# Routing a mixture of 32 experts by batches, layernorm by chunks at six stage borders, and row transposes between a block's halves

### What does this kernel compute?

```python
def _layernorm(x, axis=-1, eps=1e-05):
    m = jnp.mean(x, axis=axis, keepdims=True)
    v = jnp.var(x, axis=axis, keepdims=True)
    return (x - m) / jnp.sqrt(v + eps)

# mixture of 32 experts: idx are the 4 chosen experts of each token
fe = idx.reshape(-1)
oh = jax.nn.one_hot(fe, E, dtype=jnp.int32)
pos = (jnp.cumsum(oh, axis=0) * oh).sum(-1) - 1
keep = pos < cap
dest = jnp.where(keep, fe * cap + pos, E * cap)
...
x = x + _L0_attn_ref(_layernorm(x), ...)   # state space
x = x + _L0_ffn_ref(_layernorm(x), ...)    # 32 experts
x = x + _L1_attn_ref(_layernorm(x), ...)   # causal attention
x = x + _L1_ffn_ref(_layernorm(x), ...)    # 8 experts
x = x + _L2_attn_ref(_layernorm(x), ...)   # window attention
x = x + _L2_ffn_ref(_layernorm(x), ...)    # ternary
x = x + _L3_attn_ref(_layernorm(x), ...)   # trained at test time
x = x + _L3_ffn_ref(_layernorm(x), ...)    # 7 experts
```

### What was edited?

The routing, count and scatter of the 32 experts run in two halves of 8 tiles, one per batch of the state-space stage. Half 0 is normalised, routed and placed on VectorE while the state-space stage still finishes half 1; the second half adds the first one's counts (`base`). At the six borders after that, layernorm runs by chunks of 4 tiles: chunks 0 to 2 are normalised inside the stage before, chunk 3 at the head of the next one, and all PSUM copies of the transposed rows go to ScalarE. In the last stage the transposes of the next block, and their copy, move from behind the down projection to between the two halves of a block's up projection. Buffers move so that the early work finds free space. The diff, cut to its core:

```diff
     return dict(tp=4, fxv=2, fxa=2)
+class ChunkNorm:
+    def __init__(self, k, S, xn, free, shared=True):
+        self.k, self.S, self.xn, self.free, self.shared = k, S, xn, free, shared
+        rs = k.rs[k.turn % 2]
+        self.sd, self.rstd = rs[:, 0:NT], rs[:, NT:2 * NT]
+    def act(self, e, w, ready, chunks=range(4)):
+        w.wait_ge(self.k.g_const, 16)
+        for c in chunks:
+            h = slice(4 * c, 4 * c + 4)
+            w.wait_ge(ready, c + 1)
+            e.activation(self.sd[:, h], self.k.lnmv[:, h, 1], ACT.Sqrt, bias=self.k.c("eps")).then_inc(self.S.sd.sem, 1)
+    def tile(self, e, i):
+        k = self.k
+        return e.tensor_scalar(self.xn[:, i, :], k.X[:, i, :], k.lnmv[:, i, 0:1], self.rstd[:, i:i + 1], SUB, MUL)
+    def chunk_dve(self, e, w, c):
+        S, h = self.S, slice(4 * c, 4 * c + 4)
+        w.wait_ge(S.sd, c + 1)
+        e.reciprocal(self.rstd[:, h], self.sd[:, h]).then_inc(S.rstd.sem, 1)
+        w.wait_ge(S.rstd, c + 1)
+        w.all(self.free)
+        for i in range(4 * c, 4 * c + 4):
+            if i % 4 != 3 or not self.shared:
+                self.tile(e, i).then_inc(S.xnv.sem, 1)
+    def pool(self, e, w):
+        S = self.S
+        w.all(self.free)
+        for c in range(4):
+            w.wait_ge(S.rstd, c + 1)
+            self.tile(e, 4 * c + 3).then_inc(S.xnp.sem, 1)
+    def wait_rows(self, w, c):
+        if self.shared:
+            w.wait_ge(self.S.xnv, 3 * (c + 1))
...
+    def __init__(self, k, S, src, dst, banks, free):
+        self.k, self.S, self.src, self.dst, self.banks, self.free = k, S, src, dst, banks, free
+    def bank(self, c):
+        return self.k.b(self.banks[c % len(self.banks)])
+    def chunk_pe(self, e, w, wait_rows, c):
+        k, S, nb = self.k, self.S, len(self.banks)
+        w.wait_ge(k.g_const, 16)
+        w.all(self.free)
+        wait_rows(w, c)
+        w.wait_ge(S.fxa, c - nb + 1)
+        for j in range(4):
+            t = e.transpose(self.bank(c)[:, j * 128:(j + 1) * 128], self.src[:, 4 * c + j, :], k.c("ident"))
+        t.then_inc(S.tp.sem, 1)
+    def pe(self, e, w, wait_rows):
+        for c in range(4):
+            self.chunk_pe(e, w, wait_rows, c)
+    def chunk_act(self, e, w, c):
+        w.all(self.free)
+        w.wait_ge(self.S.tp, c + 1)
+        e.copy(self.dst[:, c * 512:(c + 1) * 512], self.bank(c)).then_inc(self.S.fxa.sem, 1)
...
@@ -605,7 +696,10 @@
             self.add_y(e, w, i)
             if n % 4 == 2:
                 self.add_y(e, w, i - 1)
+        self.after.turns_pe(e, w, 0)
+        self.after.logits_pe(e, w, 0)
         self.project_out(e, w, 1)
+        self.after.count_pe(e, w, 0)
     def norm_dve(self, e, w, b):
@@ -745,7 +839,10 @@
                 self.last_dve(e, w, 1)
             if i == 34:
                 self.out_dve(e, w, 0)
+        self.after.norm_dve(e, w, 0)
         self.gate_dve(e, w, 3)
+        self.after.route_dve(e, w, 0)
+        self.after.disp.dve(e, w, 0)
         self.out_dve(e, w, 1)
@@ -877,9 +974,13 @@
             if i == 10:
                 w.wait_ge(S.low, 2)
                 e.copy(self.bcs[64:96, 1, :], self.low[64:96, :]).then_inc(S.lw1.sem, 1)
+            if i == 40:
+                self.after.deviations_act(e, w, 0)
             if i == 20:
                 self.late_silu_z(e, w, 0)
                 self.late_silu_z(e, w, 1)
+        self.after.features_act(e, w, 0)
+        self.after.softmax_act(e, w, 0)
...
+    def __init__(self, k, A, S, idxf, kk, E, cap, banks, parts=1):
+        self.k, self.S, self.idxf, self.kk, self.E, self.cap, self.parts = k, S, idxf, kk, E, cap, parts
+        n, nt = NT * kk, NT // parts
+        self.n, self.nt = n // parts, nt
+        self.oh, self.m = A.take(nt * kk * E), A.take(nt * E // 2).bitcast(BF16)
+        self.a, self.b = (k.b(x)[:, 0:nt * E] for x in banks)
+        self.tp, self.cum, self.pos = A.take(nt * E), A.take(nt * E), A.take(nt * E)
...
@@ -959,50 +1065,56 @@
         else:
             t = e.tensor_copy(m, oh)
         t.then_inc(S.chosen.sem, 1)
-        w.wait_ge(S.cnt, 1)
-        w.mark(e.tensor_copy(tp.rearrange("p (e i) -> p e i", i=NT), self.b.rearrange("p (i e) -> p e i", e=E)))
-        w.own()
-        w.mark(e.tensor_tensor_scan(cum, k.c("resetmask")[:, 0:NT * E], tp, 0.0, MUL, ADD))
-        w.own()
+        w.wait_ge(S.cnt, h + 1)
+        w.mark(e.tensor_copy(tp.rearrange("p (e i) -> p e i", i=nt), self.b.rearrange("p (i e) -> p e i", e=E)))
+        w.own()
+        w.mark(e.tensor_tensor_scan(cum, k.c(f"resetmask{nt}")[:, 0:nt * E], tp, 0.0, MUL, ADD))
+        w.own()
+        if h + 1 < self.parts:
+            w.mark(e.tensor_copy(self.base, c3[:, :, nt - 1]))
+            w.own()
         w.mark(e.tensor_tensor(cum, cum, tp, SUB))
         w.own()
+        if h:
+            w.mark(e.tensor_tensor(c3, c3, self.base.unsqueeze(2).to_broadcast([128, E, nt]), ADD))
+            w.own()
         w.mark(e.tensor_tensor(pos.rearrange("p (i e) -> p i e", e=E), self.a.rearrange("p (i e) -> p i e", e=E),
-                               cum.rearrange("p (e i) -> p i e", i=NT), ADD))
+                               cum.rearrange("p (e i) -> p i e", i=nt), ADD))
...
+        w.mark(e.tensor_scalar(dw, keep, -1.0e6, 1.0e6, MUL, ADD))
+        w.own()
+        w.mark(e.tensor_tensor(dw, dw, dr, ADD))
+        w.own()
+        e.tensor_copy(iwi, dw).then_inc(S.iw.sem, 1)
+        e.tensor_copy(iri, dr).then_inc(S.ir.sem, 1)
...
@@ -1093,16 +1206,37 @@
             t = e.matmul(ov[row:row + wd, c * 128:(c + 1) * 128], self.hh[z][:, col:col + wd], self.w2[:, ex, :], start=True, stop=True, skip_group_check=True)
         t.then_inc(S.o.sem, 1)
+    def turns_pe(self, e, w, b):
+        k, S = self.k, self.S
+        w.wait_ge(k.g_const, 16)
+        w.wait_ge(self.before.S.scan, 63)
+        for c in (2 * b, 2 * b + 1):
+            w.wait_ge(S.xnv, 4 * c + 4)
+            w.wait_ge(S.fxa, c - 1)
+            for j in range(4):
+                t = e.transpose(k.b(c % 2)[:, j * 128:(j + 1) * 128], self.xn[:, 4 * c + j, :], k.c("ident"))
+            t.then_inc(S.tp.sem, 1)
+    def logits_pe(self, e, w, b):
+        k, S, E = self.k, self.S, self.E
+        w.wait_ge(self.before.S.scan, 64)
+        for i in range(8 * b, 8 * b + 8):
+            w.wait_ge(S.fxa, i // 4 + 1)
+            t = e.matmul(k.b(2)[:, i * E:(i + 1) * E], self.xnT[:, i * 128:(i + 1) * 128], k.s("wgT"), start=True, stop=True)
+        t.then_inc(S.lg.sem, 1)
+    def count_pe(self, e, w, b):
+        w.wait_ge(self.before.S.scan, 64)
+        w.wait_ge(self.before.S.hcv, 48)
+        self.disp.pe(e, w, b)
...
-        for i in range(NT):
-            self.f.wait(w, i // 4)
-            t = e.matmul(lg[:, i * E:(i + 1) * E], self.xnT[:, i * 128:(i + 1) * 128], k.s("wgT"), start=True, stop=True)
-        t.then_inc(S.lg.sem, 1)
-        self.disp.pe(e, w)
+        self.turns_pe(e, w, 1)
+        self.logits_pe(e, w, 1)
+        self.count_pe(e, w, 1)
         w.wait_ge(S.g_w, 16)
...
                 w.mark(t)
-            tile_stats(k, e, w, tiles, S.stats if c == 3 else None)
+            tile_stats(k, e, w, tiles, S.stats)
+            if c:
+                self.after.ln.chunk_dve(e, w, c - 1)
+    def deviations_act(self, e, w, b):
+        k, S = self.k, self.S
+        h = slice(8 * b, 8 * b + 8)
+        w.wait_ge(k.g_const, 16)
+        w.wait_ge(self.before.S.stats, 3 + b)
+        e.activation(self.sd[:, h], k.lnmv[:, h, 1], ACT.Sqrt, bias=k.c("eps")).then_inc(S.sd.sem, 1)
+    def features_act(self, e, w, b):
+        S = self.S
+        w.wait_ge(self.before.S.dB, 64)
+        for c in (2 * b, 2 * b + 1):
+            w.wait_ge(S.tp, c + 1)
+            e.copy(self.xnT[:, c * 512:(c + 1) * 512], self.k.b(c % 2)).then_inc(S.fxa.sem, 1)
+    def softmax_act(self, e, w, b):
+        S, h = self.S, slice(8 * b, 8 * b + 8)
+        w.wait_ge(S.shift, b + 1)
+        p = self.p[:, 256 * b:256 * b + 256]
+        e.activation(p, p, ACT.Exp).then_inc(S.probs.sem, 1)
+        w.wait_ge(S.xnv, 8 * b + 8)
+        w.all([(self.before.S.scan, 64), (self.before.S.hcv, 48), (self.before.S.hcp, 16)])
+        for q in range(1, 4):
+            e.copy(self.xq[q][:, h, 0:128], self.xn[:, h, :]).then_inc(S.xq.sem, 1)
     def xT_act(self, e, w, u):
...
-        self.ln.wait_rows(w, 3)
         w.wait_ge(S.ids, 4)
-        w.wait_ge(S.xq, 3)
-        self.disp.scatter(e, w, self.xe, self.xq, self.ROWS, [(k.zeroed, 624)], S.scat)
+        for b in range(2):
+            w.wait_ge(S.xnv, 8 * b + 8)
+            w.wait_ge(S.xq, 3 * b + 3)
+            self.disp.scatter(e, w, self.xe, self.xq, self.ROWS, [(k.zeroed, 624)], S.scat, b)
         for u in range(16):
             w.wait_ge(self.load[u % 4], 16 * (u // 4 + 1))
             for c in range(5):
@@ -1323,6 +1491,7 @@
...
-    def turn_dve(self, e, w, c):
-        w.wait_ge(self.S.tp, c + 1)
```

(102 more changed lines are left out.)

279 lines of the change are left out of this document (135 added, 144 removed).

### What does the profiler show before the change?

How to read it: one execution, slowest core, us unless ns; L and a number is a source line. 1 busy time by engine, 2 the same in 40 slices (tenths; PEclk the granted TensorE clock), 3 DMA queues, 4 the chain that set the end, 5 groups by cost and what they waited for, 6 DMA issues and landing times. The chain is left out here.

```text
span 1826.8 us, 24049 instructions
## 1 busy us (share of the span) xinstructions
PE 1311.7 (72%) x8892; PEld 792.3 (43%) x8892; DVE 1002.5 (55%) x1795; ACT 637.6 (35%) x1147; POOL 659.8 (36%) x635
## 2 busy tenths in 40 slices
PE   6467776320882668878697489759988989855997
PEld 2123333210551224344465234435565556655886
DVE  7899997720213688788332545375545554432334
ACT  3654232200341247677412235423333223222222
POOL 1388776067573510000031500133313420063432
PEclk9688998565896779899798789879999999877999
DMA  6266674011334222110011321060000000001112
GB/s 204 95 226 222 211 255 145 4 43 50 89 92 148 75 69 67 59 49 21 1 28 30 93 94 49 5 232 0 1 1 1 1 1 1 1 31 43 43 33 79
DMA packets 74023, 132.11 MB, mean 72 GB/s; under 512 B 12680, under 2 KB 38859, under 8 KB 73266
## 3 DMA queue, kind: packets, MB, share of 16 engines
q1 hardware_dynamic: 64978, 113.81, 18.9%
q0 software_dynamic: 8064, 14.28, 2.5%
q10 hardware_dynamic: 864, 2.49, 0.4%
HBM read 95.62 MB, written 37.21 MB: 73 GB/s over the span
## 5 line engine op out<-in xcount | busy, mean ns | idle before, releaser
L1646 DVE TENSOR_REDUCE sb_arena<-ps 128x2 f32<-128x1024 f32 (+2 forms) x192 | 211.1, 1131 | 55.8 <-PE ps L2149 30.2
L1893 ACT ACTIVATE sb_arena<-ps 128x512 f32<-128x512 f32 (+1 forms) x320 | 160.3, 554 | 65.5 <-PE ps L1946 61.9
L549 PE MATMUL ps<-sb_arena,sb_const 128*128 128x512 f32 x256 | 137.1, 682 | 28.7 <-DVE sb_arena L739 28.7
L733 DVE TENSOR_TENSOR_SCAN sb_arena<-ps,sb_arena 128x1024 f32<-128x1024 f32 x64 | 145.1, 2280 | 3.3 <-issue 3.2
L1573 PE MATMUL ps<-sb_arena 128*32 128x256 f32 (+3 forms) x1856 | 116.9, 360 | 0.4 <-ACT sb_arena L2120 0.2
L1678 POOL CAST sb_arena<-sb_arena 128x8 bf16<-128x8 f32 (+2 forms) x32 | 6.5, 203 | 297.5 <-DVE sb_arena L1646 154.6
L3385 DVE TENSOR_TENSOR sb_arena<-sb_arena,ps 128x512 f32<-128x512 f32 x56 | 38.5, 689 | 135.7 <-PE ps L3245 135.7
L1000 POOL DMA_INDIRECT xe<-sb_arena x80 | 78.1, 977 | 87.5 <-issue 67.7
L549 PEld LDWEIGHTS ps<-sb_arena,sb_const 128*128 128x128 f32 x256 | 56.1, 221 | 94.7 <-issue 54.2
L3098 POOL TENSOR_TENSOR sb_arena<-sb_arena 128x512 f32<-128x512 f32 x32 | 40.6, 1270 | 153.6 <-DVE sb_arena L2843 153.6
L913 POOL TENSOR_TENSOR sb_arena<-sb_Wreg,sb_arena 128x1024 f32<-128x1024 f32 x32 | 78.8, 2483 | 40.6 <-DMA sb_arena<-bcrows 32.3
(11 more groups left out here) (462 smaller groups left out, 2977.1 us busy)
## 6 DMA issues: line engine op xcount, KB each, us to landing
sb_arena<-bcrows SPq DMA_DIRECT2D x80, 512.0 KB, 6.6
xe<-sb_one SPq DMA_DIRECT2D x31, 258.0 KB, 9.8
sb_Wreg<-e0w SPq DMA_DIRECT2D x24, 256.0 KB, 7.0
sb_arena<-xe SPq DMA_DIRECT2D x16, 322.5 KB, 3.1
y<-sb_zero SPq DMA_DIRECT2D x16, 256.0 KB, 6.9
sb_arena<-y SPq DMA_DIRECT2D x4, 1024.0 KB, 9.0
sb_Wreg<-e1w SPq DMA_DIRECT2D x16, 256.0 KB, 2.8
sb_Wreg<-e3gu SPq DMA_DIRECT2D x1, 4096.0 KB, 15.6
```

Source lines behind the costliest of these rows:

```text
L549: t = e.matmul(k.b(self.Y + c), k.c("ident"), self.hc[i % 4][:, c * 512:(c + 1) * 512], start=False, stop=n == 15)
L733: e.tensor_tensor_scan(self.hh[i % 3], k.pair(2 * (i % 2)).rearrange("p c t -> p (c t)"), self.dB[i % 3], 0.0, MUL, ADD).then_inc(S.scan.s ...
L1646: e.tensor_reduce(dst, src, AX.X, MAX).then_inc(S.mxr.sem, 1)
L1893: e.activation(self.PT[s % 4][:, 2 * h:2 * h + 2, 0:n], bank[:, :, 0:n], ACT.Exp, scale=self.scale).then_inc(S.ex.sem, 1)
```

### How long did it take before?

| what | value |
|---|---|
| time, median of 3 runs | 1823.94 us (1823.48 to 1829.72) |
| profiled execution: time, span | 1828.6 us, 1826.8 us |
| TensorE busy | 1311.7 us (72%) |
| VectorE busy | 1002.5 us (55%) |
| GpSimd busy | 659.8 us (36%) |
| ScalarE busy | 637.6 us (35%) |
| granted clock of TensorE, mean | 0.861 |

### Did it help?

Change in run time: -3.1%.

The changed kernel takes 1768.32 us (median of 10 executions, 1763.74 to 1772.14) against 1823.71 us (10 executions, 1819.43 to 1835.02) for the kernel before: a ratio of 0.969, 95% interval 0.9669 to 0.971, or 55.4 us less. Its profiled execution took 1765.36 us, at a mean granted clock of 0.87.

The account below looks back on a forecast made before the run. The prediction took the kernel to be bound three times, where the change acts, by one engine waiting for a short serial chain. Its terms, 30 + 10 + 6 + 2 = 48 us, gave 1776 us, range 1762 to 1790.

Parts of the forecast that it names:

- 30 us for it: Stage of 32 experts: split by batches, the first scatter starts near 342 instead of 372.7 us; 30 us gained.
- the forecast had 10: Last stage: transposes between a block's halves save 10 of the 11.3 us TensorE waits for ScalarE's copy.
- a forecast of 8 us: Borders: about 6 us at the last one and 2 us at the others together.
- six of them from the last border's norm moved ahead: Last border: three quarters of the norm move ahead of it, worth about 6 us.
- some 4 us: Other borders: norms of chunks 0 to 2 stand on VectorE before the last statistics, some 4 us.
- as the forecast said: Stage of test-time training: it waits 6.24 us for its weights, whose load is issued after the last statistics.
- The warning that halved operations would keep their length: Scatter gains only 8 us, transposes and last border nothing, five closing chains grow 4 us each: 1836 us; slower: chance 0.01.

### Why the time fell by 55.4 us, and where the forecast of 48 us was right and wrong

**The main cause is the overlap of GpSimd's scatter with the routing of the other half: about 31 us.** From the last gate of the state-space stage to the first addition of the experts' rows to x, the traced kernel before took 264.00 us and the changed one 233.26 us. With the scatter alone held until both halves are placed it is 263.67 us, with the last stage's transposes put back as well 266.23 us, and with the norms back at the head of the next stage too 263.96 us. With only the transposes put back, or only the norms, it stays at 232.95 us. The run times agree less sharply: the held scatter alone cost 22.8 us (1791.16 against 1768.32 us, four executions that spread over 18 us), and beside the late transposes 32.3 us (1816.35 against 1784.06 us, on two chips); either difference is open by some 10 us. Against the kernel before, the first of 64 scatters starts at 339.61 us in the changed kernel and at 372.67 us before, the last at 421.88 and at 453.31 us, and little behind gives this back (the first addition of the experts' rows starts 29.75 us earlier). The forecast had 30 us for it, from the same reasoning: a start near 342 us, routing of a half in some 20 us (measured 20.9), and half 1's chain hidden behind half 0's scatter (placed at 372.24, wanted at 382.32). That step held. Routing in two halves is by itself worth nothing here: with the scatter held, the transposes back and the norms at the head, the first scatter started at 372.03 us.

**The transposes between a block's halves: about 16 us, where the forecast had 10.** With them alone put back behind the down projection the kernel took 1784.06 us instead of 1768.32, a difference open by some 10 us; the trace of the last stage narrows it to 16.5 us. The mechanism was right, and the size was off: the forecast took the idle time that the profile's groups of instructions put down to the wait for ScalarE's copy (11.3 us in all). A block however fell from 6.24 to 5.47 us, by 0.77 us, of which only 0.52 is that wait. The other 0.25 us doesn't show as a wait: before, the two transposes were followed by the wait and cost their whole 0.38 us, after, in a stream of matmuls, the next ones begin 0.22 us behind their start, and the 16 matmuls of the up projection take 0.1 us less. From the stage's first transposes to its last down projection that makes 140.4 us where it was 156.2 before, and 156.9 with the transposes back.

**The borders: a forecast of 8 us, six of them from the last border's norm moved ahead, and that reason failed.** The last border did shrink as forecast: from the last statistics to the logits 7.76 us before, 2.15 us after. But with all four chunks normalised at the head of the stage it is 5.2 us, so only 3.1 of the 5.6 us belong to the norms ahead; the other 2.5 us came with the norm by chunks and the table load, which no run separates, and that some six came out was luck. At the earlier borders they win in one place, into the 8 experts (from the last statistics to the first logits 5.19 us with the norms at the head, 3.89 us as made), and lose in others: VectorE's chain that closes the stage before grows by 2.0 us in the stage of 32 experts (23.58 to 25.61 us), by 2.0 us in the ternary stage and by 1.0 us in the window stage; the forecast had reckoned with some 4 us. The stage trained at test time gains nothing for it, as the forecast said, since its weights come late (6.35 us from the statistics to its first projections before, 6.30 after). In sum, normalising all four chunks at the head gave 1764.26 us, no slower than the change as made (1768.32, intervals overlapping); beside a held scatter and late transposes it gave 1809.19 us, with the norms ahead 1816.35. So the norms ahead bring nothing and may cost some us; part of those 4 and 7 us is TensorE's clock, which differed between the traces by 3.0 and 4.6 us.

**What the rest is made of.** By the run times 55.4 − 32.3 − 15.7 = 7.4 us are left, but each of these terms is open by some 10 us, so the traced executions are the better witness. They lie 63 us apart (1828.6 and 1765.36 us): 30.7 us are the overlap, 15.8 us the last stage's blocks, 4.6 us a lower clock of TensorE in the third stage (causal attention) of the kernel before, and about 12 us in sum the borders and the last stage's count. With the scatter held, the transposes late and the norms at the head all at once the kernel was still 16 us faster than before (1809.19 against 1825.19 us; 10 to 23 by its interval). Between its trace and the one before, 17 us apart, some 7 us are again TensorE's clock, which is not shown to belong to the change. The others are three things: the norm goes through the border by chunks (last statistics to the last stage's logits 5.21 us, before 7.76), the square root's table is no longer loaded behind the statistics (before at 893.27, 1175.18 and 1583.48 us, 1.28 us each, in that kernel at 878.49, 1158.16 and 1560.41 us, ahead of the wait), and the last stage's count stands between a block's halves (from the first up projection to the first scatter 14.16 us, before 16.15). With the roots held to the last statistics and the count put back as well, the kernel took 1815.72 us, 6.5 us more, with overlapping intervals; but the table load did not return to the chain in that run, so how the rest divides among the three stays open.

**The sum.** Against the forecast's terms of 30, 10 and 8 us the traces have about 31, 16 and 12 us; of the 7.4 us between the forecast gain (48) and the measured one (55.4) the transposes are the largest part that is shown. At the borders the sum was nearly right with a wrong reason. The warning that halved operations would keep their length did not come true: a half's routing took 20.9 us of the about 35 us that a whole one took.

### What carries over to other kernels?

When a long queue of transfers on one engine waits for a chain on another, halve the chain's work and start the queue with the first half; halving without the overlap gains nothing, and the second half must be ready before the first half's queue runs out (here with 10 us to spare). Read the price of a stall in a repeated block from the distance between the same instruction in two blocks, not from the idle time that the profile lists by groups of instructions, which here showed two thirds of it. Work moved ahead of a border is only gained if it doesn't lengthen the chain that closes the stage before; compare both sides of the border in one sum.

### What was unexpected of the hardware?

**GpSimd's scatters get longer beside VectorE.** The issue of an indirect scatter took 0.97 us alone (421.88 us) but 1.48 us at 353.90, when VectorE ran an operation with two inputs from on-chip memory at 353.84, and 1.67 us at 362.26, beside such an operation of 1.22 us; another beside such an operation hardly grew (1.02 us at 355.69). The timelines of the change as made, and of the kernel before with an undisturbed scatter:

```profile
361.86 1.22 DVE L1059 TENSOR_TENSOR sb_arena<-sb_const,sb_arena 128x1024 f32<-128x1024 f32 x1
362.26 1.67 POOL L1112 DMA_INDIRECT xe<-sb_arena  x1 [0.30 <-issue]
```

```profile
453.31 0.97 POOL L1000 DMA_INDIRECT xe<-sb_arena  x1 [0.30 <-issue]
```

With the transposes alone put back the same two scatters took 1.48 and 1.68 us. Over all 64 it made 82.27 us from the first start to the last, before 80.64. The Trainium skill, page "GPSIMD Engine Reference", section "1. Specifications", says that GpSimd shares its interfaces to the on-chip memory with VectorE, and that there is contention with VectorE's instructions that have two inputs from there; the two rows agree, and the price here was 1.6 us.

**The same matmuls took up to 1.8 times as long.** The last stage's 32 logits matmuls took 6.84 us in the change as made, at a granted clock of 0.50, the lower of the two levels, and 3.80 us in the run with the norms at the head of the next stage. The projections of the stage trained at test time started at 0.50 in the former (8 transposes, then 2.96 us of waiting) and at 1.00 in the latter (16 transposes, then 1.61 us of waiting), and took 12.25 and 10.56 us. Windows of TensorE (stretch, us, busy time and matmuls, granted clock, DMA share, GB/s), the change as made:

```profile
1161.50:1164.00 2.50, 0.04 (x1) 0.50 1.03 430
1164.00:1166.50 2.50, 2.50 (x4) 0.50 0.98 419
...
1546.30:1553.00 6.70, 6.70 (x35) 0.50 0.01 2
```

and the run with the norms at the head of the next stage:

```profile
1162.00:1164.50 2.50, 2.50 (x8) 1.00 1.01 433
```

The Trainium skill, page "TensorE: Matmul & The Clock Gate", Part 1, has the clock set by how busy the engine has been recently; these two rows agree. The same projections took 10.56 us in all three traces of the changed kernel with the norms at the head, and 12.1 to 13.0 us in all four with the norms ahead. But 16 transposes and a short wait are not enough: in the kernel before they stood ahead of the projections too, at 0.50, with 0.64 us of waiting, and the projections started at 0.50 and took 12.85 us.

```profile
1202.20:1204.70 2.50, 2.46 (x4) 0.50 1.01 433
```

The logits are less clear as well: with all three parts put back the norms stand at the head, and they took 6.84 us there.

**The third stage met a lower clock in some traces.** Between its first and second chunk's statistics lie 26.7 us in the kernel before and in the runs with the scatter held, with the transposes back and with both, and 22.1 us in the change as made. Windows in that stretch, of the kernel before and then of the one after:

```profile
761.00:788.00 27.00, 22.37 (x259) 0.75 0.14 40
```

```profile
729.00:751.00 22.00, 16.68 (x254) 1.00 0.16 47
```

So 4.6 us of the 63 us between the two profiled executions (1828.6 and 1765.36 us) belong to this, and no run shows that a part of the change is the reason. Of the changed kernel and its variants, the lower clock appeared in this stretch in three of four traces with the norms ahead, and in none of the three with the norms at the head; but the kernel before has them at the head too, and has it. Whether the norms have to do with it stays open.
